# Input tokens in two halves ahead of the weights, and LayerNorm ahead of the weight splits, in a two-layer cross-attention kernel on 8 cores

## The chip, the cores and the metric

The kernel runs on the 8 cores of one Trainium2 chip. Each core computes 128 of the 1024 output tokens on its own (half of a sequence of 256) and needs the whole sequence for the first self-attention. No core talks to another. The metric is the device time in microseconds of the slowest core.

## What is computed

Two transformer layers follow each other. Each has a LayerNorm and self-attention, a LayerNorm and cross-attention on a context, and a LayerNorm and a feed-forward network, with residual sums. Layer 0 has 16 heads of 64, layer 1 has 16 heads of 8.

```python
# x (4, 256, 128), ctx (4, 256, 96)
# layer 0
h = layernorm(x);  x = attention(h, h, sa_wq, sa_wk, sa_wv, sa_wo) + x     # wq, wk, wv: 128 x 1024
h = layernorm(x);  x = attention(h, ctx, ca_wq, ca_wk, ca_wv, ca_wo) + x   # wk, wv: 96 x 1024
h = layernorm(x);  p = h @ ff_w1;  x = (p[..., :512] * gelu(p[..., 512:])) @ ff_w2 + x
# layer 1: the same two attentions with width 128, then
x = x + gelu(layernorm(x) @ mlp_w1.T) @ mlp_w2.T
```

## The kernel before

Everything is held in SBUF; each weight is loaded once, by one queue of DMAs that SP issues in a fixed order, and by a few from ACT and GpSimd. The compute engines each run a hand-written list of steps (`ORDER`, line 65), one list per engine, in strict order; a step waits on semaphores for what it needs. A step is named by its kind, a unit and an index. Units 0 and 1 are the self-attention of layer 0 for the token tiles 0 and 1, units 2 and 3 its cross-attention, units 4 and 5 the two attentions of layer 1.

The steps of the head, in which the change lies:

- `stat` (line 873): VectorE takes mean and variance of a token tile in three instructions, and GpSimd raises the variance to the power -0.5 (line 468). After the second tile's power GpSimd issues the load of the cross k weights into `wk_ca_hi` (line 471).
- `z` (line 883): VectorE normalises the tile; GpSimd then adds the bias row to the residual x (line 480). In unit 0 GpSimd waits there for the load of `rows`.
- `ln` (lines 534 and 886): TensorE transposes z; VectorE scales it, and in unit 0 splits it in a high part (rounded to fp32r) and a low part (the remainder).
- `wsplit` of unit 0: the self-attention's q and k weights come in four quarters, `wqk_f` (the memory of `probsT`). ACT copies a quarter to its high part (line 777), and VectorE (quarters 0 and 1, line 870) or GpSimd (quarters 2 and 3, line 481) subtracts it for the low part. `wsplit1` does the same for the cross k weights in two halves, on GpSimd (line 484); their fp32 copy lies in the memory of `V1[1]`, which GpSimd clears afterwards (line 492).
- `q` and `k` (line 547): three fp32r products per 128 columns (high by high, high by low, low by high). ACT rounds the result to a high part (line 784), and VectorE takes the low part (line 902).
- `ctx`: the context is transposed by TensorE and split likewise. `v` (line 599): an fp32 product. `SP`: scores of two blocks of heads. `S`: VectorE's maximum and ACT's exponential. `N`: VectorE's normalisation of the probabilities (line 928). `T`: their transposition by TensorE (line 673), copied to SBUF by ACT or VectorE. `PV`, `o`, `add`: values, output projection, residual sum.
- `warm` (line 528): TensorE multiplies a tile of ones into a bank that nobody reads. It is a fill-in where TensorE would stand idle.

Results of projections share two banks of PSUM in turn, so a projection waits until the one two before it has been taken out of its bank. SP's queue begins with x (both token tiles in one DMA, line 441), the identity, the context, the cross v weights and quarters 1 to 3; quarter 0 and the columns of constants are ACT's. In the input `wqk_sa` a quarter is a strip of 2 KB in each of 128 rows of 8 KB.

## Time and profile before

| | |
|---|---|
| median of 3 runs | 153.26 us (153.18 to 153.98) |
| the profiled execution's own time | 152.39 us |
| its span on the slowest core (core 1) | 149.7 us (all cores: 148.3 to 149.7) |
| busy on that core: PE, VectorE, ACT, GpSimd | 132.3, 102.6, 104.3, 20.2 us |
| moved by DMA | 8.79 MB |

The span runs from the first to the last instruction of a core; the time of an execution has some 3 us more around it. In the rows below PE is TensorE's matmuls, DVE is VectorE, POOL is GpSimd, and a letter q behind an engine's name is its sequencer, which issues DMAs. L878 is line 878 of the kernel. Each row of a timeline gives start and length in us; "x2" merges two instructions of a kind, and the bracket says how long the engine stood idle before and what released it. An fp32 matmul leaves two records, so a fill-in is two.

### The profile page before, as it was taken

Reading aid. Unit: us, or ns where it says so; the run is one execution under the profiler, and the core shown is the slowest. Engines: PE = TensorE matmul, PEld = TensorE weight load, DVE = VectorE, ACT = ScalarE, POOL = GpSimd, SP = SyncE. Lnnn points to the kernel's source line nnn. Section 1 sums busy time; section 2 is a strip of 40 time slices with the busy share of each in tenths; the row PEclk is TensorE's granted clock in tenths of the full one; section 3 lists DMA queues with packets and bytes.
Section 4 is the critical chain, followed back from the end, with each engine's and each line's share of the span. In section 5 each row is a group of like instructions: output and inputs, shape, how many; then the busy total and the mean of one; then the engine's idle time right before and its main releaser. Section 6 shows DMA issues by size and latency. Waiting matters only on the chain.

```text
span 149.1 us, 3653 instructions; the slowest of 8 cores (148.3 to 149.7 us)
## 1 busy us (share of the span) xinstructions
PE 133.2 (89%) x1252; PEld 110.5 (74%) x1252; DVE 101.8 (68%) x287; ACT 104.4 (70%) x324; POOL 19.9 (13%) x40
## 2 busy tenths in 40 slices
PE   7099977999999999999999999899979996899953
PEld 7067744878997789878888989788868784777742
DVE  0194729989898956979679972765987743689530
ACT  3116566889989798978998965286899913599612
POOL 3040197000000100020000030211002200010120
PEclk9999999999999999999999999999999999999999
DMA  3989999950000000000000000000000000000000
GB/s 85 196 239 309 251 339 314 372 182 2 4 0 0 4 0 4 0 0 2 4 0 4 0 2 0 4 0 0 0 7 0 0 4 0 0 0 7 2 0 18
DMA packets 4001, 8.79 MB, mean 59 GB/s; under 512 B 816, under 2 KB 1552, under 8 KB 3856
## 3 DMA queue, kind: packets, MB, share of 16 engines
q1 hardware_dynamic: 3584, 7.88, 18.2%
q0 software_dynamic: 112, 0.39, 1.2%
q10 hardware_dynamic: 288, 0.29, 0.9%
q8 instruction: 10, 0.16, 0.5%
q14 instruction: 7, 0.06, 0.1%
HBM read 8.50 MB, written 0.07 MB: 57 GB/s over the span
## 4 chain that ended last, share of the span: by engine, by line
PE 66%; ACT 10%; DVE 9%; issue 7%; DMA 4%; POOL 1%; SPq 1%; ACTq 0%; DVEq 0%; POOLq 0%
PE bank L673 11%; PE bank L701 10%; PE bank L642 9%; PE bank L726 6%; ACT probs L822 6%; PE bank L533 4%; DMA ctx_tokens<-in_ctx 4%; PE bank L608 4%; PE bank L753 3%; PE bank L597 3%; DVE probs L928 3%; PE bank L521 3%; PE bank L765 2%; DVE neg_max L920 2%; PE bank L573 2%
## 5 line engine op out<-in xcount | busy, mean ns | idle before, releaser
L822 ACT ACTIVATE probs<-bank,neg_max 128x256 f32<-128x256 f32 x96 | 45.4, 499 | 5.4 <-DVE neg_max L920 5.2
L920 DVE TENSOR_REDUCE neg_max<-bank 128x2 f32<-128x512 f32 x48 | 31.7, 682 | 5.1 <-PE bank L655 2.6
L673 PE MATMUL bank<-ident,probs 128*128 128x128 f32 x192 | 27.8, 277 | 0.9 <-DVE probs L928 0.9
L834 ACT ACTIVATE probsT<-bank 128x512 f32<-128x512 f32 x38 | 23.1, 619 | 3.9 <-PE bank L673 3.7
L673 PEld LDWEIGHTS bank<-ident,probs 128*128 128x128 f32 x192 | 21.4, 141 | 4.6 <-DVE probs L928 2.0
L928 DVE TENSOR_SCALAR probs<-probs,rd 128x256 f32<-128x256 f32 x64 | 21.5, 378 | 1.1
L822 ACT ACTIVATION_READ_ACCUMULATOR probs<-bank,neg_max 128x1 f32 x96 | 22.1, 231 | 0.0
L533 PE MATMUL bank<-ones 128*128 128x128 f32 x104 | 17.6, 305 | 1.1 <-DVE ones L865 1.1
L701 PE MATMUL bank<-probsT,v 128*64 128x128 f32 x256 | 17.5, 279 | 0.0
L468 POOL TENSOR_TENSOR rstd<-ve,half_neg 128x1 f32<-128x1 f32 x10 | 5.7, 575 | 82.4 <-DVE ve L882 82.4
L533 PEld LDWEIGHTS bank<-ones 128*128 128x128 f32 x104 | 15.5, 216 | 1.4 <-DVE ones L865 1.1
L701 PEld LDWEIGHTS bank<-probsT,v 128*64 128x64 f32 x256 | 13.6, 136 | 2.4 <-issue 1.2
L726 PE MATMUL bank<-wo_s,o_un 128*128 128x128 f32 x80 | 12.6, 291 | 0.0
L726 PEld LDWEIGHTS bank<-wo_s,o_un 128*128 128x128 f32 x80 | 10.1, 190 | 1.9 <-issue 1.1
L642 PE MATMUL bank<-k_hi,q_hi 64*128 64x256 f32 x64 | 10.8, 328 | 0.4 <-DVE q_lo L904 0.2
L642 PEld LDWEIGHTS bank<-k_hi,q_hi 64*128 64x128 f32 x64 | 6.2, 184 | 4.4 <-ACT probs L822 2.5
L642 PE MATMUL bank<-k_lo,q_hi 64*128 64x256 f32 x64 | 9.3, 278 | 0.0
L642 PE MATMUL bank<-k_hi,q_lo 64*128 64x256 f32 x64 | 9.2, 277 | 0.0
L904 DVE SCALAR_TENSOR_TENSOR k_lo<-bank,k_hi 128x512 fp32r<-128x512 f32 x8 | 5.5, 687 | 4.0 <-ACT k_hi L787 4.0
L840 ACT ACTIVATE o_un<-bank 128x256 f32<-128x256 f32 x16 | 6.5, 403 | 2.5 <-PE bank L701 2.5
L904 DVE SCALAR_TENSOR_TENSOR q_lo<-bank,q_hi 128x512 fp32r<-128x512 f32 x8 | 5.5, 687 | 3.8 <-ACT q_hi L787 3.8
L939 DVE COPY probsT<-bank 128x512 f32<-128x512 f32 x10 | 6.7, 683 | 1.2 <-PE bank L673 1.2
(105 smaller groups left out, 221.6 us busy)
## 6 DMA issues: line engine op xcount, KB each, us to landing
wo_s<-in_wo SPq DMA_DIRECT2D x1, 1024.0 KB, 15.7
probsT<-in_wqk_sa SPq DMA_DIRECT2D x3, 256.0 KB, 8.6
wv_sa_s<-in_wv_sa SPq DMA_DIRECT2D x1, 512.0 KB, 10.1
wq_ca_s<-in_wq_ca SPq DMA_DIRECT2D x1, 512.0 KB, 13.0
wo_s<-in_wo SPq DMA_DIRECT2D x1, 512.0 KB, 15.0
vcols<-in_vcols SPq DMA_DIRECT2D x1, 512.0 KB, 16.6
w_0s<-in_w SPq DMA_DIRECT2D x1, 512.0 KB, 16.2
wqk_sa_s<-in_wqk_sa SPq DMA_DIRECT2D x1, 512.0 KB, 16.9
```

The lines of the kernel that those rows point to most:

```text
L533: mm(pv_bank[:, 3 * P:4 * P], ones[:, 0:P], ones[:, 0:P], start=True, stop=True)
L642: last = mm(banks_of[half][:, j * S:(j + 1) * S], q_part[cross][rs, t, ts], k_part[cross][rs, t, :], start=(n == 0), stop=(n == 2))
L673: last = nc.tensor.transpose(t_bank[g % 2][:, kb * 256 + j * P:kb * 256 + (j + 1) * P], probs[:, g % 4, j, kb * P:(kb + 1) * P], ident[:, :])
L701: last = mm(pv_bank[HD0 * par:HD0 * (par + 1), j * P:(j + 1) * P], V0[cross][:, kb, h * HD0:(h + 1) * HD0], probsT[:, (g + par) % 4, kb, j ...
L726: last = mm(b[:, 0:D], o_un[:, k, :], w[:, cross, k, :], start=(k == 0), stop=(i == 3 and k == ks[-1]))
L822: last = fn(probs[:, g % 4, j, :], score_bank[score_bank_of(g)][:, j * S:(j + 1) * S], ACT.Exp, bias=neg_max[:, g % 4, j:j + 1], accum_out ...
L834: fn(probsT[:, g % 4, :, :].rearrange("p a b -> p (a b)"), t_bank[g % 2][:, :], ACT.Copy).then_inc(t_copied_act, 1)
L840: fn(o_un[:, 2 * i:2 * i + 2, :].rearrange("p a b -> p (a b)"), pv_bank[:, 0:2 * P], ACT.Copy).then_inc(o_copied, 1)
L904: nc.vector.scalar_tensor_tensor(part_of(task, 1), b[:, :].rearrange("p (a c) -> p a c", a=len_of(task)), SCALE0 if kind == "q" else 1.0, ...
L920: nc.vector.tensor_reduce(neg_max[:, g % 4, :], scores, AX.X, ALU.max, negate=True).then_inc(max_done, 1)
L928: last = nc.vector.tensor_scalar(probs[:, g % 4, j, :], probs[:, g % 4, j, :], rd[:, g % 4, j:j + 1], None, ALU.mult)
L939: nc.vector.tensor_copy(probsT[:, g % 4, :, :].rearrange("p a b -> p (a b)"), t_bank[g % 2][:, :]).then_inc(t_copied_dve, 1)
```

## The change

1. x is loaded in two DMAs of one token tile each: tile 1 first on SP's queue, tile 0 first on ACT's. Each has its own semaphore. ACT's queue then has the columns, and quarter 0 third.
2. The input `wqk_sa` is laid out so that each quarter is contiguous.
3. In VectorE's order both tiles' LayerNorm stands ahead of the splits of quarters 0 and 1; tile 1's statistics come first. TensorE transposes tile 1 first, has 13 fill-ins ahead of it (6 stood ahead of the context's transposition before) and 11 between LayerNorm and the context's transposition, which moves behind LayerNorm. v12 moves behind SP00.
4. GpSimd splits quarters 2 and 3 right after the statistics, ahead of the additions of the bias rows. The cross k weights are split by VectorE, one half after k02's low part, one ahead of S10. GpSimd clears `V1[1]` in a step of its own (`vclear10`), behind unit 1's statistics.
5. All four orders are written anew to the end. T00, T37 and T57 are copied by ACT in place of VectorE, T56 by VectorE in place of ACT. There are 57 fill-ins in place of 52: 32 instead of 11 up to SP01, 25 instead of 41 behind it (ahead of ln40 one instead of eight). In the feed-forward network ln21 comes ahead of down00, and a scaling of layer 1's q weights (`scale10`) moves into it.

The orders of ACT and VectorE are cut to their first lines here.

```diff
--- before.py
+++ after.py
@@ -64,38 +64,39 @@
 
 ORDER = {
     "pe": """
-        warm00 warm00 warm00 warm00 warm00 warm00 ctx10 warm00 warm00 ln00 warm00 ln01 v12 q00 k00 warm00 q01 k01 SP00 v01 v02
-        k02 warm00 SP01 q02 v00 T00 T01 k03 q03 PV00 SP02 T02 v03 k10 T03 SP03 k12 T04 PV01 SP10 k11 T05 k13 T06 PV02 SP11 o00
-        T07 T10 o01 o02 PV03 SP12 o03 T12 T11 v10 SP13 PV10 ln10 T13 v13 T14 q20 T15 PV11 SP20 o10 T16 q21 T17 SP21 PV12 o11
-        T20 PV13 SP22 o12 o13 T21 v11 SP23 T22 ln11 PV20 q30 q31 T23 T24 SP30 PV21 T25 o20 T26 SP31 PV22 T27 T30 SP32 PV23 o21
-        T31 T32 SP33 PV30 T33 T34 o22 o23 T35 PV31 T36 T37 PV32 ln20 o30 PV33 o31 o32 o33 gate00 up00 warm00 warm00 down00
-        ln21 gate01 up01 down01 k51 warm00 warm00 ln30 warm00 warm00 warm00 q40 q41 warm00 ln31 k40 k42 warm00 warm00 warm00
-        warm00 k43 warm00 warm00 k41 SP40 k50 warm00 SP41 vbias00 T40 T41 SP42 v40 vbias01 T42 R40 T43 v41 SP43 PV40 T44 T45
-        PV41 R42 R41 T46 T47 PV42 o40 R43 PV43 o41 o42 o43 warm00 warm00 warm00 warm00 warm00 warm00 warm00 warm00 ln40 warm00
-        warm00 q50 warm00 q51 SP50 warm00 warm00 warm00 warm00 v50 SP51 warm00 warm00 warm00 T51 warm00 T50 SP52 R50 warm00
-        T53 T52 SP53 PV50 T54 T55 R51 PV51 T56 R52 T57 PV52 o50 R53 PV53 o51 o52 o53 warm00 warm00 warm00 warm00 ln50 warm00
-        up10 warm00 up11 down10
+        warm00 warm00 warm00 warm00 warm00 warm00 warm00 warm00 warm00 warm00 warm00 warm00 warm00 ln01 warm00 ln00 warm00
+        warm00 warm00 warm00 warm00 warm00 warm00 warm00 warm00 warm00 warm00 ctx10 warm00 k00 warm00 q00 warm00 warm00 warm00
+        warm00 warm00 q01 k01 SP00 v12 v00 v02 SP01 q02 k02 warm00 T00 T01 q03 v01 SP02 k03 v03 T02 PV00 SP03 T03 k10 k11 T04
+        SP10 PV01 T06 T05 k12 k13 SP11 PV02 T07 o00 o01 o02 T10 SP12 PV03 v10 o03 T12 T11 SP13 PV10 T13 ln10 v11 q20 T14 T15
+        PV11 SP20 o10 T16 PV12 SP21 T17 q21 T20 o11 o12 T21 PV13 SP22 o13 T23 PV20 SP23 T22 ln11 v13 q30 T24 PV21 SP30 T25 o20
+        T26 q31 SP31 PV22 T27 T30 o21 SP32 PV23 T31 T32 SP33 PV30 T33 o22 T34 o23 T35 PV31 T36 T37 PV32 o30 ln20 PV33 o31 o32
+        o33 gate00 up00 ln21 warm00 warm00 warm00 warm00 down00 gate01 up01 down01 k51 ln30 q41 q40 ln31 k40 k42 k43 SP40 k41
+        warm00 warm00 k50 SP41 T40 T41 vbias00 SP42 v41 vbias01 T42 v40 R40 SP43 T43 PV40 R41 T44 T45 PV41 T46 R42 T47 PV42
+        o40 R43 PV43 o41 o42 o43 warm00 v50 ln40 warm00 warm00 warm00 q50 q51 SP50 warm00 warm00 warm00 warm00 warm00 warm00
+        SP51 warm00 warm00 warm00 T51 T50 SP52 R50 PV50 T52 T53 SP53 T54 R51 T55 R52 PV51 T56 T57 PV52 o50 R53 PV53 o51 o52
+        o53 warm00 warm00 warm00 ln50 warm00 warm00 up10 up11 down10
     """,
     "act": """
-        wsplit00 ctx10 wsplit01 v12 q00 k00 wsplit03 q01 k01 wsplit02 v01 S00 k02 v02 S01 q02 v00 T01 S02 q03 k03 S03 T02 S04
-        PV00 v03 k10 T03 S05 S06 T04 PV01 k12 S07 T05 S10 k11 T06 PV02 k13 S11 T07 S12 PV03 T10 S13 S14 T11 S15 T12 v10 T13
...
+        wsplit00 ctx10 wsplit01 k00 q00 wsplit02 q01 k01 wsplit03 v12 S00 v00 v02 S01 q02 k02 S02 q03 T00 v01 S03 T01 k03 S04
+        S05 v03 T02 PV00 S06 T03 k10 T04 k11 S07 S10 PV01 k12 T05 T06 S11 PV02 S12 k13 T07 S13 PV03 T10 S14 T11 v10 S15 T12
...
     """,
     "dve": """
-        stat00 stat01 z00 wsplit00 z01 ln00 ln01 wsplit01 q00 k00 q01 ctx10 k01 S00 S01 k02 N00 N01 q02 S02 T00 S03 N02 k03
-        q03 S04 N03 N04 S05 S06 k10 N05 S07 N06 k12 S10 S11 N07 k11 N10 k13 scale11 S12 N11 S13 N12 S14 S15 N13 add00 stat10
...
+        stat01 stat00 z00 z01 ln00 ln01 wsplit00 wsplit01 k00 q00 q01 k01 S00 S01 N00 ctx10 S02 N01 q02 k02 wsplit10 S03 q03
+        N02 S04 S05 k03 N03 N04 S06 S07 N05 N06 wsplit11 S10 k10 k11 N07 N10 S11 k12 S12 N11 N12 S13 k13 S14 N13 S15 add00
...
     """,
     "pool": """
-        stat00 stat01 z00 z01 wsplit02 wsplit10 wsplit03 wsplit11 stat10 stat11 z10 stat20 z11 z20 stat21 z21 stat30 stat31
-        z31 z30 R40 R42 R41 R43 stat40 R50 R51 R52 R53 z40 stat50 z50
+        stat00 stat01 wsplit02 wsplit03 z00 stat10 vclear10 z01 stat11 z11 z10 stat20 z20 stat21 stat30 z21 stat31 z30 z31 R40
+        R41 R42 R43 stat40 z40 R50 R51 R52 R53 stat50 z50
     """,
 }
 
@@ -138,7 +139,9 @@
     if kind == "ln":
         return [("side_ready", "pe", 1), ("h32_ready", "dve", 1)] + ([("h_hi_ready", "dve", 1), ("h_lo_ready", "dve", 1)] if u == 0 else [])
     if kind == "wsplit":
-        return [("w_hi_ready", "act", 1), ("w_lo_" + splitter(i), splitter(i), 1)] if u == 0 else [("ca_lo_ready", "pool", 1)]
+        return [("w_hi_ready", "act", 1), ("w_lo_" + splitter(i), splitter(i), 1)] if u == 0 else [("ca_lo_ready", "dve", 1)]
+    if kind == "vclear":
+        return [("consts_set", "none", 1)]
     if kind == "T":
         engine = copier(BLOCKS * u + i)
         return [("t_ready", "pe", 1), ("t_copied_" + engine, engine, 1)]
@@ -365,7 +368,8 @@
             o_copied, x_ready, bias_ready, gelu, act0_ready, act1_ready, q_scaled, rd_spread, r_ready, o_scaled)}
         assert set(counts.total) <= set(sems)
         consts_set, ones_set = sem("consts_set"), sem("ones_set")
-        x_loaded, consts_loaded, rows_loaded, ctx_loaded = sem("x_loaded"), sem("consts_loaded"), sem("rows_loaded"), sem("ctx_loaded")
+        x_loaded = [sem(f"x{tt}_loaded") for tt in range(TT)]
+        consts_loaded, rows_loaded, ctx_loaded = sem("consts_loaded"), sem("rows_loaded"), sem("ctx_loaded")
         wqk_loaded = [sem(f"wqk_sa{j}_loaded") for j in range(4)]
         wk_ca_loaded, wk_ca_hi_loaded, wq_ca_loaded = sem("wk_ca_loaded"), sem("wk_ca_hi_loaded"), sem("wq_ca_loaded")
         stored = sem("stored")
@@ -438,12 +442,12 @@
         with nc.Block() as block:
             @block.sync
             def _(sp):
-                sp.dma_start(X[:, :, :], x_in.rearrange("(t p) d -> p t d", p=P)).then_inc(x_loaded, 16)
+                sp.dma_start(X[:, 1, :], x_in[P:2 * P, :]).then_inc(x_loaded[1], 16)
                 sp.dma_start(full(ident), ident_in).then_inc(consts_loaded, 16)
                 sp.dma_start(C[:, :, :], ctx_in.rearrange("(t p) d -> p t d", p=P)).then_inc(ctx_loaded, 16)
                 sp.dma_start(full(wv0[1]), wv0_ca).then_inc(w_loaded["wv0c"], 16)
                 for j in range(1, 4):
-                    sp.dma_start(wqk_f[:, j, :, :], wqk_sa[:, j, :, :]).then_inc(wqk_loaded[j], 16)
+                    sp.dma_start(wqk_f[:, j, :, :], wqk_sa[j, :, :, :]).then_inc(wqk_loaded[j], 16)
                 sp.dma_start(full(wv0[0]), wv0_sa).then_inc(w_loaded["wv0"], 16)
                 sp.dma_start(full(rows), rows_in).then_inc(rows_loaded, 16)
                 sp.dma_start(wk_ca_f, wk_ca).then_inc(wk_ca_loaded, 16)
@@ -481,15 +485,10 @@
                     elif kind == "wsplit" and u == 0:
                         pool.wait_ge(w_hi_ready, nth(w_hi_ready, *task))
                         nc.gpsimd.tensor_tensor(wqk_lo[:, i, :, :], wqk_f[:, i, :, :], wqk_hi[:, i, :, :].bitcast(F32), ALU.subtract).then_inc(w_lo_pool, 1)
-                    elif kind == "wsplit" and u == 1:
-                        pool.wait_ge(wk_ca_loaded, 16)
-                        pool.wait_ge(wk_ca_hi_loaded, 16)
-                        cs = slice(i * 512, (i + 1) * 512)
-                        nc.gpsimd.tensor_tensor(wk_ca_lo[:, cs], wk_ca_f[:, cs], wk_ca_hi[:, cs].bitcast(F32), ALU.subtract).then_inc(ca_lo_ready, 1)
-                        if i == 1:
-
-                            pool.wait_ge(ca_lo_ready, nth(ca_lo_ready, *task))
-                            nc.gpsimd.memset(V1[1][:, :, :, :], 0.0).then_inc(consts_set, 1)
+                    elif kind == "vclear":
+
+                        pool.wait_ge(ca_lo_ready, nth(ca_lo_ready, "wsplit", 1, 1))
+                        nc.gpsimd.memset(V1[1][:, :, :, :], 0.0).then_inc(consts_set, 1)
                     elif kind == "N":
                         g = BLOCKS * u + i
                         pool.wait_ge(rd_ready, nth(rd_ready, *task))
@@ -767,8 +766,9 @@
 
             @block.scalar
             def _(act):
-                act.dma_start(wqk_f[:, 0, :, :], wqk_sa[:, 0, :, :]).then_inc(wqk_loaded[0], 16)
+                act.dma_start(X[:, 0, :], x_in[0:P, :]).then_inc(x_loaded[0], 16)
                 act.dma_start(full(cols), cols_in).then_inc(consts_loaded, 16)
+                act.dma_start(wqk_f[:, 0, :, :], wqk_sa[0, :, :, :]).then_inc(wqk_loaded[0], 16)
                 fn = nc.scalar.activation
                 for task in order["act"]:
                     kind, u, i = task
@@ -870,9 +870,14 @@
                     if kind == "wsplit" and u == 0:
                         dve.wait_ge(w_hi_ready, nth(w_hi_ready, *task))
                         tt_op(wqk_lo[:, i, :, :], wqk_f[:, i, :, :], wqk_hi[:, i, :, :].bitcast(F32), ALU.subtract).then_inc(w_lo_dve, 1)
+                    elif kind == "wsplit" and u == 1:
+                        dve.wait_ge(wk_ca_loaded, 16)
+                        dve.wait_ge(wk_ca_hi_loaded, 16)
+                        cs = slice(i * 512, (i + 1) * 512)
+                        tt_op(wk_ca_lo[:, cs], wk_ca_f[:, cs], wk_ca_hi[:, cs].bitcast(F32), ALU.subtract).then_inc(ca_lo_ready, 1)
                     elif kind == "stat":
                         if u == 0:
-                            dve.wait_ge(x_loaded, 16)
+                            dve.wait_ge(x_loaded[i], 16)
                         else:
                             dve.wait_ge(x_ready, nth(x_ready, *x_update(u, i)))
                         nc.vector.bn_stats(stats[:, i, :], X[:, i, :]).then_inc(stats_done, 1)
@@ -987,7 +992,7 @@
     f = lambda name: np.asarray(i[name])
     a = {}
     q, k = (f(f"L0_xattn_sa_w{c}").reshape(D, 4, 256) for c in "qk")
-    a["wqk_sa"] = np.stack([q, k], 2)
+    a["wqk_sa"] = np.stack([q, k], 2).transpose(1, 0, 2, 3)
     a["wq_ca"], a["wk_ca"] = f("L0_xattn_ca_wq"), f("L0_xattn_ca_wk")
     a["wv0_sa"], a["wv0_ca"] = f("L0_xattn_sa_wv"), f("L0_xattn_ca_wv")
     a["wo0"] = np.stack([f(f"L0_xattn_{k}_wo").reshape(8, P, D) for k in ("sa", "ca")]).transpose(2, 0, 1, 3)
```

## Rows read from the trace of the kernel before

**Rows 1.** The page: busy time by engine, and TensorE's 40 slices in tenths.

```profile
PE 132.3 (88%) x1252; PEld 109.5 (73%) x1252; DVE 102.6 (69%) x287; ACT 104.3 (70%) x324; POOL 20.2 (14%) x40
...
PE   7049997899999999999999999899989996799953
```

**Rows 2.** Timeline, 8 to 10 us: start, length, engine, line, operation, [idle before].

```profile
8.58 0.29 DVE L878 BATCH_NORM_STATS2 stats<-x_res 128x6 f32<-128x128 f32 x1 [7.58 <-DMA x_res<-in_x]
...
9.20 0.28 DVE L878 BATCH_NORM_STATS2 stats<-x_res 128x6 f32<-128x128 f32 x1
9.43 1.09 POOL L468 TENSOR_TENSOR rstd<-ve,half_neg 128x1 f32<-128x1 f32 x2 [7.71 <-DVE ve L882]
```

**Rows 3.** The same timeline, 11 to 14 us.

```profile
11.73 0.63 ACT L779 ACTIVATE wqk_sa_hi<-probsT 128x512 fp32r<-128x512 f32 x1 [0.72 <-DMA probsT<-in_wqk_sa]
...
13.12 0.29 DVE L898 TENSOR_TENSOR h_lo<-h,h_hi 128x128 fp32r<-128x128 f32 x1
13.33 0.69 DVE L872 TENSOR_TENSOR wqk_sa_lo<-probsT,wqk_sa_hi 128x512 fp32r<-128x512 f32 x1
...
13.56 0.36 PE L521 MATMUL bank<-h_hi,wqk_sa_hi 128*128 128x256 f32 x1
```

**Rows 4.** DMA issues: line, count, KB each, us from issue to landing.

```profile
probsT<-in_wqk_sa ACTq DMA_DIRECT2D x1, 256.0 KB, 7.5
...
x_res<-in_x SPq DMA_DIRECT2D x1, 128.0 KB, 7.8
...
out<-x_res SPq DMA_DIRECT2D x1, 64.0 KB, 1.6
```

**Rows 5.** Windows: stretch, busy us by engine, granted clock, DMA share, GB/s.

```profile
0.00:4.00 4.00, 2.93 (x12) 2.63 (x12) 0.17 (x1) 1.28 (x1) 1.19 (x6) 1.00 0.51 82
24.00:28.00 4.00, 2.49 (x16) 1.59 (x15) 3.96 (x8) 1.45 (x4) 2.14 (x2) 1.00 1.01 331
```

**Rows 6.** Timeline of PE: q01, SP00 and k10 begin.

```profile
15.92 0.39 PE L521 MATMUL bank<-h_hi,wqk_sa_hi 128*128 128x256 f32 x1 [0.24 <-DVE q_lo L904]
...
17.77 0.39 PE L642 MATMUL bank<-k_hi,q_hi 64*128 64x256 f32 x2
...
31.76 0.69 PE L521 MATMUL bank<-c_hi,wk_ca_hi 96*128 96x256 f32 x1
```

**Rows 7.** Timeline of POOL: z00 and z01, quarter 2, cross k, quarter 3.

```profile
18.06 1.06 POOL L480 TENSOR_TENSOR x_res<-x_res,rows 128x128 f32<-128x128 f32 x2 [6.90 <-DMA rows<-in_rows]
19.08 1.26 POOL L483 TENSOR_TENSOR wqk_sa_lo<-probsT,wqk_sa_hi 128x512 fp32r<-128x512 f32 x1
21.36 1.28 POOL L488 TENSOR_TENSOR wk_ca_lo<-v,wk_ca_hi 96x512 fp32r<-96x512 f32 x1 [1.02 <-DMA wk_ca_hi<-in_wk_ca]
22.60 1.29 POOL L483 TENSOR_TENSOR wqk_sa_lo<-probsT,wqk_sa_hi 128x512 fp32r<-128x512 f32 x1
```

**Rows 8.** Timeline of DVE on core 0.

```profile
6.42 0.29 DVE L878 BATCH_NORM_STATS2 stats<-x_res 128x6 f32<-128x128 f32 x1 [5.41 <-DMA x_res<-in_x]
...
21.73 0.69 DVE L904 SCALAR_TENSOR_TENSOR k_lo<-bank,k_hi 128x512 fp32r<-128x512 f32 x1 [3.25 <-ACT k_hi L787]
```

**Rows 9.** Timeline of DVE on core 1: the k_lo of quarter 2.

```profile
22.13 0.69 DVE L904 SCALAR_TENSOR_TENSOR k_lo<-bank,k_hi 128x512 fp32r<-128x512 f32 x1 [1.54 <-ACT k_hi L787]
```

**Rows 10.** Line 928 at 20 to 30, then 40 to 92 us: min/median/max ns.

```profile
L928 DVE TENSOR_SCALAR probs<-probs,rd x6: 334/640/1349, 22.9 to 29.4; 128x256 f32<-128x256 f32 x6
...
L928 DVE TENSOR_SCALAR probs<-probs,rd x50: 347/352/357, 39.9 to 86.9; 128x256 f32<-128x256 f32 x50
```

**Rows 11.** Timeline of PE: fill-ins of ones, first and late transpositions.

```profile
1.06 2.93 PE L533 MATMUL bank<-ones 128*128 128x128 f32 x12 [1.06 <-DVE ones L865]
9.66 0.66 PE L545 MATMUL bank<-ident,ctx_tokens 128*96 128x128 f32 x2 [5.68 <-DMA ctx_tokens<-in_ctx]
...
121.89 1.95 PE L533 MATMUL bank<-ones 128*128 128x128 f32 x16
...
143.90 0.30 PE L539 MATMUL bank<-ident,z 128*128 128x128 f32 x1 [1.40 <-DVE z L885]
```

19 lines of the change are left out of this document (10 added, 9 removed).

## Prediction

> **What bounds the kernel now.** I read the page first, then the timeline of the head, the DMA issues, and one group of lines for the slowed steps. All stages after the head are TensorE's: PE is busy for 88% of the span, and from about 30 us on nearly every slice of it is full [rows 1]. The head is not. On core 1, the slowest, nothing computes between the first fill-ins and the landing of x: the statistics start at 8.58, after 7.58 us of waiting for that DMA, although x is the first of SP's transfers [rows 2]. LayerNorm then takes until 13.41 (h_lo's start 13.12 and its 0.29), and the first projection q00 starts at 13.56 [rows 3]. The first scores SP00 start at 17.77 and the first cross k product k10 at 31.76 [rows 6].
>
> There is a second binder in the head, which one sees by holding two cores side by side. Core 0 has its x at 6.42, 2.16 us ahead of core 1, yet its k_lo of the third weight quarter starts at 21.73 against 22.13: its VectorE has sat idle for 3.25 us there, core 1's for 1.54 [rows 8, 9]. So 1.8 us of the 2.16 us lead were lost to something that doesn't follow x. It is GpSimd's queue: z00 and z01 wait 6.90 us for the bias rows, and behind them stands the split of quarter 2 (19.08), then the cross k split, waiting for its own DMA (21.36), then quarter 3 (22.60) [rows 7]. Making x faster alone would therefore bring little; the change takes away both.
>
> **x first, in halves.** Issue to landing is 7.8 us for x, 128 KB, and 1.6 us for the output store, 64 KB, on a quiet queue [rows 4]; these bound the landing of the halves: 0.75 + 1.6 = 2.4 us to 8.5 us. In the first 4 us the engines move 82 GB/s x 4 = 328 KB [rows 5], while what will then lie ahead of any weight is 128 KB of x, 64 KB of ident and 29 KB of cols. What shared the engines with x before was the first weight quarter, on ACT's queue from the first moment (7.5 us to landing [rows 4]). I take 4.0 us, near the lower end, as 221 KB fit into those 328 KB. The price is on ACT's queue: the quarter's issue moves behind x and cols, about 1 us; at its old 7.5 us it lands at 9.2, and its hi copy of 0.63 [rows 3] then ends at 9.9, just when the split needs it.
>
> The Trainium skill, "DMA: Bandwidth & Descriptors", section "Issuing engines are not separate DMA queues", says that transfers of all issuing engines run on the same 16 DMA engines, and that two issuers save only issue time. By that rule the second queue gives x nothing beyond one issue, and only the order behind x can help; the sum where order doesn't help either is rival A.
>
> **LayerNorm ahead of the splits.** From x: GpSimd's first power starts 0.85 us after the first statistics, the second tile's statistics come 0.62 after the first's (9.20 against 8.58) [rows 2], and the first power now stands behind both: X + 1.47. From the first power to the end of h_lo it was 13.41 - 9.43 = 3.98 [rows 2, 3]. In this lay the split of quarter 0, 0.69 [rows 3]; it goes, and I credit 0.35 of its 0 to 0.69. TensorE now turns tile 1 first, with a fill-in between, while VectorE still wants tile 0 first; a fill-in is two of the records that took 2.93 / 12 = 0.244, the transposition one [rows 11], so 0.4 to 0.7, taken 0.55. LayerNorm ends at X + 1.47 + 3.98 - 0.35 + 0.55 = X + 5.65. Split 0 now follows it, 0.69, and 0.15 to the first product as before: k00 at X + 6.5 = 10.5, against 13.56. So the path after x grows by 1.5 us, and x pays 4.5.
>
> From q00 to SP00 it was 17.77 - 13.56 = 4.2 [rows 3, 6]; the same four products stand there, so SP00 could start at 14.7. Against it stands quarter 1: ACT waits for it ahead of k00's evacuation, and VectorE splits it ahead of k00's low part. Before, it had landed when its copy started, 11.73 [rows 3]. Unchanged, it gives 11.73 + 0.63 + 0.69 for the split, 0.69 for k_lo (a step of the same width [rows 9]): q01 at 13.8, and SP00 1.85 later, as from 15.92 to 17.77 [rows 6]: 15.7. GpSimd's own load of the cross k weights (384 KB) is issued right behind the powers, so it moves forward with x and shares engines with the quarters; at 82 to 331 GB/s [rows 5] it could push them by 1.2 us and more (17.0 with 1.3). Contiguous quarters and fewer bytes ahead of them pull the other way. I take 14.8, next to the 14.7 of the chain, since x and the first quarter no longer lie in each other's way: 3.0 us gained, with ends 0.8 (17.0) and 3.8 (14.0).
>
> **GpSimd's queue without the rows' wait.** In the stretch from SP00 to k10, 14.0 us before, two things go: core 1's 1.54 us idle for the chain through GpSimd [rows 9], and the slowing of the first normalisations. These took up to 1.35 us a step at 22.9 to 29.4 and a steady 0.352 later [rows 10], and the slow ones ran while GpSimd was splitting [rows 7]: the first pair lost up to 2 x (1.349 - 0.352) = 2.0 to it, of which I take 1.7. What comes in: v12, whose place was ahead of q00 before: two passes of 512 columns, 8 x 0.122 = 0.98 by the fill-ins' 1.95 / 16 [rows 11]; the cross split on VectorE, 0.69; and GpSimd's z00 and z01, together 1.06 [rows 7], which may now meet the first normalisation, 0 to 1.06, taken 0.5. Sum: 1.54 + 1.7 - 0.98 - 0.69 - 0.5 = 1.1 gained (0.3 to 1.9). The new wait on VectorE is that for the cross k weights; behind it are queued the max of SP01's second half, q03's low part and a normalisation, for which ACT's exp and TensorE's transpositions wait. Both copies had landed by 21.36 [rows 7]. VectorE got to k02's low part, which precedes the wait, 4.4 us after SP00 (22.13 - 17.77) [rows 6, 9], now at the earliest 14.8 + 4.4 = 19.2; with a normalisation and two more steps ahead of it nearer 21.4. So 0 to 2.2, taken at nothing; each us that the load comes later than that costs one.
>
> The Trainium skill, "SBUF — State Buffer", section "SBUF: two separate sides", says why such steps slow: VectorE and GpSimd share a port pair that one of them locks for a whole instruction, also against a VectorE step with two SBUF inputs while GpSimd reads SBUF. The slow normalisations agree; by it the quarter splits on VectorE, too, could wait for GpSimd's split of 1.26, which speaks against the 0.69 above, and the sum would be 0.6 less.
>
> **Later stages.** The second cross split adds 0.69 to VectorE where TensorE sets the pace: 0 to 0.69, taken 0.3. The memset of V1[1] now follows unit 1's power on GpSimd, with z01 and a further power behind it, beside normalisations: 0 to 0.7, taken 0.1. The rest of the orders: fewer fill-ins, LayerNorm of the feed-forward earlier, a weight scaling moved into it, four transposed copies on the other engine. No row shows the balance; I take 0 and one VectorE step of 0.69 [rows 3] either way.
>
> **Sum.** 3.0 + 1.1 - 0.3 - 0.1 = 3.7 us. The profiled execution took 152.39 with a span of 149.7; its span becomes 146.0 and its time 148.7. The median of the runs is 0.87 above that execution, so 153.26 - 3.7 = 149.6.
>
> **Rivals.**
> A, x is no sooner: the landing is set by the DMA engines' start or by one late engine. Core 0 had x at 6.42 with the same queue [rows 8], so engines differ; against it, the 328 KB. With only one issue's 0.4 saved, X is 8.1, k00 14.6, 1.0 later than before, 4.1 later than forecast; the GpSimd part stays: 153.6.
> B, the weights bind: quarters as late as before, or later by GpSimd's load, SP00 at 17.0, 2.2 later: 151.8. For it: quarter 1 was just in time for its copy [rows 3], and its engines are still loading at full rate when the stage needs them (331 GB/s at 24 to 28 us) [rows 5].
> C, the fill-ins bind. Their records take 0.244 in the first 4 us and 0.122 later [rows 11]: the lower and the upper level, 1.2 and 2.4 GHz, though the granted clock of the first stretch is given as 1.00 [rows 5]. Thirteen fill-ins now stand ahead of the first transposition and eleven between it and k00: at the upper level 11 x 0.244 = 2.7 us, which VectorE hides; at the lower 5.4. After a start at 1.06 the first thirteen end at 7.4 at the lower level, the transpositions at 8.3, ctx10 starts at 13.7 and k00 at 14.3: 3.8 later, 153.4. Against it: q00 ran fast [rows 3] after a busy stretch that began only at 9.66 [rows 11].
> D, slower: later stages lose fill-ins (8 become 1 ahead of ln40), and TensorE falls back to the lower level. A gap of 1.40 us ahead of ln50 was followed by no slow records [rows 11]. Where it decides: the low level lasted at least 2.93 us at the start, so one fall costs at least 1.5; it must happen at three of the gaps (ln30, ln40, ln50) to turn the sign: 149.6 + 4.5 = 154.1.
>
> **Chances.** Forecast 0.74; A 0.04, B 0.11, C 0.06, D 0.05. About 0.5% (0.77 us) is what a measurement here can tell from no change. Faster: forecast and B, 0.85; same: most of A and C, 0.07; slower: D and the rest, 0.08. The bounds of the terms run from 3.8 + 1.9 + 0.7 = 6.4 gained to 0.8 + 0.3 - 0.7 - 0.7 - 0.7 = 1.0 lost; all at one end is unlikely, so 147.2 (6.1 gained) to 152.4, which takes in B and leaves out A, C and D.
>
> **What would show it.** Statistics should start at about 4 us, k00 at 10.5, SP00 at 14.8; GpSimd's quarter splits before 17 with no wait for rows; first normalisations near 0.35 each; k10 near 27.7. After that the two traces should run in parallel. Statistics later than 6 us, a long ACT wait for quarter 1 or VectorE's for the cross weights, or half-rate products at 10 to 14 us would make the forecast wrong.

## The result, and the profile after

The changed kernel takes 147.0 us (146.67 to 147.38) beside 153.52 for the kernel before: a ratio of 0.958, 95% interval 0.954 to 0.962. In a second set it took 147.77 (0.964, 0.960 to 0.969); the ten executions have a median of 147.3. A few executions of some kernels, in which one die ran slower at a lower granted clock or which lay more than 1.5% above the kernel's fastest, are left out of all times and ratios here. Forecast were 149.6 and 147.2 to 152.4: the direction is right, the gain is 6.5 us (5.5 in the second set) against 3.7, and the recorded median lies 0.2 below the range. The profiled execution took 147.38 with a span of 145.4, on core 0.

The page of the changed kernel, for [rows 1]:

```profile
PE 131.8 (91%) x1262; PEld 109.8 (75%) x1262; DVE 100.6 (69%) x287; ACT 104.6 (72%) x326; POOL 17.5 (12%) x38
...
PE   7899999999999999999999998977999956899773
```

TensorE's work is the same; the thin slices at the start are gone. The timeline of the changed kernel, core 0, for [rows 2, 3, 6, 7]:

```profile
3.21 0.29 DVE L883 BATCH_NORM_STATS2 stats<-x_res 128x6 f32<-128x128 f32 x1 [2.21 <-DMA x_res<-in_x]
...
4.67 1.07 POOL L472 TENSOR_TENSOR rstd<-ve,half_neg 128x1 f32<-128x1 f32 x2 [2.94 <-DVE ve L887]
...
9.93 0.36 PE L520 MATMUL bank<-h_hi,wqk_sa_hi 128*128 128x256 f32 x1 [0.19 <-issue]
...
10.99 0.63 ACT L779 ACTIVATE wqk_sa_hi<-probsT 128x512 fp32r<-128x512 f32 x1 [0.79 <-DMA probsT<-in_wqk_sa]
...
13.21 1.28 POOL L487 TENSOR_TENSOR wqk_sa_lo<-probsT,wqk_sa_hi 128x512 fp32r<-128x512 f32 x1 [6.83 <-ACT wqk_sa_hi L779]
...
14.62 0.38 PE L641 MATMUL bank<-k_hi,q_hi 64*128 64x256 f32 x2
...
15.91 1.26 POOL L487 TENSOR_TENSOR wqk_sa_lo<-probsT,wqk_sa_hi 128x512 fp32r<-128x512 f32 x1 [1.43 <-ACT wqk_sa_hi L779]
...
18.33 0.45 POOL L484 TENSOR_TENSOR x_res<-x_res,rows 128x128 f32<-128x128 f32 x1 [1.15 <-DMA rows<-in_rows]
18.43 0.77 DVE L933 TENSOR_SCALAR probs<-probs,rd 128x256 f32<-128x256 f32 x2
...
22.67 0.68 DVE L877 TENSOR_TENSOR wk_ca_lo<-v,wk_ca_hi 96x512 fp32r<-96x512 f32 x1
...
29.44 0.36 PE L520 MATMUL bank<-c_hi,wk_ca_hi 96*128 96x256 f32 x1
```

On the slowest core (core 0 here, core 1 before) x is there at 3.21 instead of 8.58, the first product at 9.93 instead of 13.56, SP00 at 14.62 instead of 17.77. From SP00 to o00 TensorE has no idle stretch above 0.15 us on any core but core 0, which has one of 0.28; before, every core had one or two, 0.8 to 2.5 us in all. GpSimd's splits of quarters 2 and 3 no longer stand behind the wait for the rows, and the first pair of normalisations takes 0.77 us together instead of up to 1.35 each [rows 10]. VectorE's split of the cross k weights waits for nothing.

The table gives when a step starts, as the median of the eight cores' own timelines in each kernel's profiled execution, then the median time and the ratio to the kernel before, which took 153.1 to 153.5 in the six comparisons. "k00" is the first product of the q and k weights, which is q00 in the orders of before (before, E4, E8 to E10, E15). In these T07 stands behind o00, in the others ahead of it; what that does to the o00 column is told with E13. E1 to E17 are told below.

```
                                 x      k00    SP00   o00    gate00  time    ratio [95%]
before                           7.31   12.25  16.83  41.21  91.53   153.52
after                            3.12    9.79  14.22  37.49  86.75   147.00  0.958 [0.954, 0.962]
after, second set                2.91   10.18  14.52  37.87  87.12   147.77  0.964 [0.960, 0.969]
E1  after, x's loads undone      5.04   11.39  15.74  39.02  88.27   148.92  0.972 [0.968, 0.976]
E2  after, x whole but first     3.60    9.96  14.31  37.58  86.83   147.27  0.961 [0.957, 0.964]
E3  after, quarters strided      2.97   10.70  15.77  39.11  88.37   149.47  0.974 [0.970, 0.979]
E4  before + loads               3.12   11.39  15.97  39.92  90.50   152.72  0.997 [0.993, 1.000]
E5  after, all loads undone      7.49   15.90  20.25  43.51  92.77   154.12  1.007 [1.003, 1.010]
E6  after, split 0 first         2.89   14.57  18.91  42.19  91.45   152.37  0.995 [0.992, 0.999]
E7  after, context first         3.10   15.19  19.54  42.80  92.05   152.67  0.995 [0.991, 0.999]
E8  E4 + VectorE's order         3.04   11.96  17.16  40.86  91.45   153.36  1.002 [0.998, 1.006]
E9  E8 + PE's order in the head  3.29    9.34  13.79  40.16  90.73   152.28  0.994 [0.990, 0.998]
E10 E4 + GpSimd's order          3.00   11.68  16.45  40.53  91.11   153.67  0.999 [0.995, 1.004]
E11 after, rows ahead of splits  2.89    9.78  14.18  38.70  87.97   148.34  0.972 [0.966, 0.978]
E12 after, cross k on GpSimd     2.87    9.72  14.09  38.67  87.92   148.93  0.974 [0.968, 0.981]
E13 after, middle of before      2.83   10.10  14.45  37.71  87.44   148.01  0.967 [0.963, 0.972]
E14 after, tail of before        2.90    9.52  13.96  37.22  86.47   147.43  0.963 [0.959, 0.968]
E15 before + fill-ins            7.48   12.56  16.54  41.56  91.85   153.43  1.002 [0.998, 1.006]
E16 after + fill-ins             3.08   10.02  14.37  37.63  86.88   147.65  0.963 [0.959, 0.967]
E17 E14 + fill-ins               2.95    9.64  13.98  37.25  86.50   147.24  0.961 [0.955, 0.966]
```

### The profile page after: what moved, and what is told of

Read it like the earlier page. It is cut to its first block, busy times and chain, and to the rows that moved or that the text cites. A ratio compares the mean times of both kernels' runs of the same rounds, so it can differ in the third digit from the quotient of the medians.

```text
span 145.4 us, 3657 instructions; the slowest of 8 cores (143.1 to 145.4 us)
## 1 busy us (share of the span) xinstructions
PE 131.8 (91%) x1262; PEld 109.8 (75%) x1262; DVE 100.6 (69%) x287; ACT 104.6 (72%) x326; POOL 17.5 (12%) x38
## 2 busy tenths in 40 slices
DMA packets 4018, 8.81 MB, mean 61 GB/s; under 512 B 832, under 2 KB 1568, under 8 KB 3872
## 4 chain that ended last, share of the span: by engine, by line
PE 68%; DMA 9%; issue 7%; ACT 5%; DVE 5%; SPq 2%; POOL 1%; ACTq 0%; DVEq 0%; POOLq 0%
PE bank L672 15%; PE bank L700 11%; PE bank L641 9%; DMA wv_sa_s<-in_wv_sa 9%; PE bank L725 6%; PE bank L607 4%; PE bank L764 3%; ACT probs L822 3%; PE bank L572 2%; PE bank L705 2%; PE bank L654 2%; PE bank L752 2%; PE bank L532 2%; PE bank L520 2%; PE bank L596 1%
## 5 line engine op out<-in xcount | busy, mean ns | idle before, releaser
L834 ACT ACTIVATE probsT<-bank 128x512 f32<-128x512 f32 x40 | 24.4, 619 | 2.2 <-PE bank L672 2.2
L933 DVE TENSOR_SCALAR probs<-probs,rd 128x256 f32<-128x256 f32 x64 | 19.9, 353 | 1.1
L532 PE MATMUL bank<-ones 128*128 128x128 f32 x114 | 16.9, 296 | 1.1 <-DVE ones L865 1.1
L929 DVE RECIPROCAL rd<-den 128x2 f32<-128x2 f32 x32 | 5.1, 160 | 3.6 <-ACT probs L822 3.4
L538 PE MATMUL bank<-ident,z 128*128 128x128 f32 x10 | 2.9, 295 | 4.6 <-DVE z L890 4.3
```

The costliest lines, as they stand in the source:

```text
L532: mm(pv_bank[:, 3 * P:4 * P], ones[:, 0:P], ones[:, 0:P], start=True, stop=True)
L834: fn(probsT[:, g % 4, :, :].rearrange("p a b -> p (a b)"), t_bank[g % 2][:, :], ACT.Copy).then_inc(t_copied_act, 1)
L933: last = nc.vector.tensor_scalar(probs[:, g % 4, j, :], probs[:, g % 4, j, :], rd[:, g % 4, j:j + 1], None, ALU.mult)
```

## The experiments

### The loads one by one (E1 to E3)

```diff
 E1
-sp.dma_start(X[:, 1, :], ...)    # and on ACT: X[:, 0, :], cols, quarter 0
+sp.dma_start(X[:, :, :], ...)    # and on ACT: quarter 0, cols
 E2
-sp.dma_start(X[:, 1, :], ...)    # and on ACT: X[:, 0, :], cols, quarter 0
+sp.dma_start(X[:, :, :], ...)    # and on ACT: cols, quarter 0
 E3
-np.stack([q, k], 2).transpose(1, 0, 2, 3)    # wqk_sa[j, :, :, :]
+np.stack([q, k], 2)                          # wqk_sa[:, j, :, :]
```

> The changed kernel with one thing undone: x is one transfer on SP's queue again, and ACT's queue starts with the first weight quarter, as before; the quarters stay contiguous and all orders stay changed. Theory (the order of the loads is what made x early): the first statistics come at 7 to 8.5 us, k00 at 13.5 to 15, since the path from x to k00 is 6.5 us in the changed orders, and the time is 3.5 to 5 us above the changed kernel's, about 151. Rival (contiguous quarters alone freed the transfer engines for x): statistics at 4 to 5 us and the time within 1 us of the changed kernel's.

> The changed kernel with x as one transfer on SP's queue; ACT's queue starts with cols and then the first quarter, so x still has nothing of weight beside it. Theory (order alone): statistics at 3.2 to 4 us, time within 0.6 us of the changed kernel's. Rival (halves on two queues are needed): statistics a microsecond or more later than 3.2, time 1 us or more above the changed kernel's.

> The changed kernel with the quarters laid out as before (each partition's quarter in four strips of 1 KB a row pitch apart), all else changed. Theory (order alone made the head earlier): statistics and k00 unchanged within 0.3 us, time within 0.7 us of the changed kernel's. Rival (contiguity makes the quarters land in time): the copy of quarter 1 starts 1 us or more later than 11.0, SP00 with it, time 148 to 149.

(In E3 a quarter is one strip of 2 KB in each row of 8 KB, not four of 1 KB.) E1 came out between its two theories: with contiguous quarters alone x comes at 5.04, so order gives the other 1.9 us; the time rises by 1.9 (1.7 against the median of ten), as k00 follows x by 6.35 us there and by 6.67 in the changed kernel. For x itself order would be enough: in E3, with strided quarters, it comes at 2.97. E2: x comes 0.5 to 0.7 us later in one piece, but in the time two queues bring nothing that can be measured (147.27). Below are a row of the DMA issues on core 0 for E2, then two for E3; on core 0 of the changed kernel the half of x on ACT's queue has 2.8, quarter 0 has 6.8 and the other quarters have 8.7:

```profile
x_res<-in_x SPq DMA_DIRECT2D x1, 128.0 KB, 2.8
```

```profile
probsT<-in_wqk_sa SPq DMA_DIRECT2D x3, 256.0 KB, 10.4
...
probsT<-in_wqk_sa ACTq DMA_DIRECT2D x1, 256.0 KB, 8.3
```

E3's rival holds: x is as early as ever, but strided quarters land later after their issue and bind: as the median of the eight cores 7.2 instead of 6.2 us on ACT's queue and 9.9 instead of 7.7 on SP's. On core 3 of E3 the timeline has VectorE idle ahead of both splits:

```profile
10.21 0.63 ACT L779 ACTIVATE wqk_sa_hi<-probsT 128x512 fp32r<-128x512 f32 x1 [6.80 <-DMA probsT<-in_wqk_sa]
...
10.88 0.69 DVE L872 TENSOR_TENSOR wqk_sa_lo<-probsT,wqk_sa_hi 128x512 fp32r<-128x512 f32 x1 [2.01 <-ACT wqk_sa_hi L779]
...
13.57 0.69 DVE L872 TENSOR_TENSOR wqk_sa_lo<-probsT,wqk_sa_hi 128x512 fp32r<-128x512 f32 x1 [2.00 <-ACT wqk_sa_hi L779]
```

Part of the price is TensorE's clock on two cores: from 12.0 to 14.5 us the granted clock is 0.59 on core 3 and 0.50 on core 5, and 1.00 on the other six.

### Loads alone, orders alone (E4, E5)

E4 is the kernel before with items 1 and 2 of the change, E5 the changed kernel with the edits of E1 and E3 together.

> The kernel before with only the loads changed (x in halves first on two queues, first quarter third on ACT's queue, contiguous quarters); every order of work is as before. Theory (the prediction's: faster x alone brings little, since GpSimd's wait for the bias rows holds the cross k split): statistics near 3.5 us, SP00 2.5 to 4 us earlier than before, but the split of quarter 2 on GpSimd still near 18 to 19 us and k10 only 0.3 to 1 us earlier; time 152.5 to 153. Rival (the loads alone are the gain): k10 2.5 us or more earlier, time 149.5 to 150.5.

> The changed kernel with every load as before (x whole on SP's queue, the first quarter ahead of cols on ACT's queue, strided quarters): only the orders of work and the place of the cross k splits are changed. Theory (in the head loads and orders need each other; in the changed orders k00 comes 6.6 us and SP00 11 us after x, and x is at 7.3 again): SP00 near 18.3, k10 near 32.7, later than before, of which the middle gives back about 1.1 us; time 152 to 153. Rival (the orders carry the gain by themselves, since the loads alone gave 0.6 us): SP00 no later than before, time 147.5 to 149.

Neither half is worth much by itself: the loads give some 0.5 us, and the orders alone make the kernel 0.7% slower. Together they give 6 us. E4's theory was right on the size and wrong on the place. The timeline of core 2 in E4:

```profile
4.44 0.34 DVE L887 TENSOR_SCALAR z<-x_res,mv,rstd 128x128 f32<-128x128 f32 x1
7.65 0.69 DVE L874 TENSOR_TENSOR wqk_sa_lo<-probsT,wqk_sa_hi 128x512 fp32r<-128x512 f32 x1 [2.86 <-ACT wqk_sa_hi L781]
8.26 0.34 DVE L887 TENSOR_SCALAR z<-x_res,mv,rstd 128x128 f32<-128x128 f32 x1
```

The first tile is normalised at 4.44; the second stands behind the split of quarter 0, for which VectorE waits 2.86 us.

### The waits in line ahead of LayerNorm (E6 to E9)

```diff
 E6, VectorE
-stat01 stat00 z00 z01 ln00 ln01 wsplit00 wsplit01
+stat01 stat00 z00 wsplit00 z01 ln00 ln01 wsplit01
 E7, PE: ctx10 from ahead of k00 to behind the sixth fill-in
 E8, E4 with VectorE
-stat00 stat01 z00 wsplit00 z01 ln00 ln01 wsplit01
+stat00 stat01 z00 z01 ln00 ln01 wsplit00 wsplit01
 E9, E8 with PE (and v12 behind wsplit02 on ACT)
-warm00 x6 ctx10 warm00 warm00 ln00 warm00 ln01 v12 q00 k00 warm00 q01 k01 SP00
+warm00 x13 ln00 warm00 ln01 warm00 x11 ctx10 q00 k00 warm00 q01 k01 SP00 v12
```

> The changed kernel with one thing undone in VectorE's order: the split of quarter 0 stands between z00 and z01 and that of quarter 1 behind the LayerNorms, as before. Theory (every in-order queue that meets a late DMA ahead of LayerNorm holds the whole head): z01 waits for ACT's copy of quarter 0, which ends at 8.8 to 9.6 us; k00 at 11.4 to 12 instead of 9.8, time 148.3 to 149. Rival (the split has to be done ahead of k00 anyway, so its place is free): k00 within 0.5 us of 9.8, time 146.8 to 147.5.

> The changed kernel with one thing undone in PE's order: the transposition of the context (ctx10), which waits for the context's DMA, stands ahead of both LayerNorm transpositions, behind six fill-ins, as before. Theory: PE stands at ctx10 until 7.5 to 8.5 us, and seven fill-ins and both transpositions follow; LayerNorm's transpositions come 2 us or more later than 6.3 us, k00 at 11.5 to 12.5, the clock of some cores falls to 0.50 after the idle stretch, time 148.5 to 150. Rival (the context lands early enough, since x and the quarters no longer stand in its way): k00 within 0.5 us of 9.8, time 146.8 to 147.5.

> The kernel before with the changed loads and one further edit: in VectorE's order both LayerNorms stand ahead of the splits of quarters 0 and 1 (z00 z01 ln00 ln01 wsplit00 wsplit01 instead of z00 wsplit00 z01 ln00 ln01 wsplit01). GpSimd, ACT and PE keep their orders. Theory (with the loads alone, VectorE's wait of 2.9 us for the split of quarter 0 stood ahead of z01 and held LayerNorm; this wait is what kept early x from helping): k00 near 10, SP00 near 14.5, but k10 only near 29 since GpSimd's queue still waits for the rows; time 151.5 to 152. Rival 1 (nothing is gained until GpSimd's queue is changed too): SP00 within 0.5 us of 16.0 and time 152.8. Rival 2 (this wait is the whole of it): k10 near 27.5 as the median of the cores, time 150 to 150.5.

> The kernel before with four edits of the head and nothing else: the changed loads; VectorE's LayerNorms ahead of the splits of quarters 0 and 1; on PE the transposition of the context behind both LayerNorm transpositions, with 13 and 11 fill-ins ahead of the one and of the other; and v12 behind SP00 on PE and ACT. GpSimd's order, the cross k splits on GpSimd, middle and tail are as before. Theory (the three waits that stand in order ahead of the first projection, x, VectorE's for quarter 0 and PE's for the context, have to go together): k00 near 10, SP00 near 14.4, k10 about 1.2 us later than in the changed kernel's reckoning since GpSimd still waits for the rows; the middle and the fall-back of the clock stay; time 149.5 to 150.5. Rival (GpSimd's queue binds as hard as the others): SP00 near 14.4 but k10 no earlier than 30, time 151.5 to 152.5.

E6 and E7 undo one step of one queue each and lose 5 of the 6 us, far more than was expected. E6 shows why. The timeline of its core 0, then of its core 7:

```profile
7.76 0.69 DVE L872 TENSOR_TENSOR wqk_sa_lo<-probsT,wqk_sa_hi 128x512 fp32r<-128x512 f32 x1 [2.57 <-ACT wqk_sa_hi L779]
...
9.27 2.62 PE L532 MATMUL bank<-ones 128*128 128x128 f32 x22
...
12.08 0.36 PE L520 MATMUL bank<-h_hi,wqk_sa_hi 128*128 128x256 f32 x1
...
9.89 0.47 PE L538 MATMUL bank<-ident,z 128*128 128x128 f32 x1 [3.84 <-DVE z L890]
...
10.80 4.70 PE L532 MATMUL bank<-ones 128*128 128x128 f32 x22
```

Core 0 pays the 2 us that were forecast (k00 at 12.08), and so do two others (11.83 and 12.10). On core 7 TensorE stood idle for 3.84 us, its granted clock was 0.50 to 0.54 from 9.0 to 15.5 us (the lower level, 1.2 GHz), and the eleven fill-ins behind the transposition took 4.70 us instead of 2.62; ctx10, ACT's copy of quarter 1 and k00 (15.69) stand behind them. Five of the eight cores went this way, with eleven fill-ins in 3.69 to 4.70 us and k00 at 14.21 to 15.69. In E7 TensorE idles 3.1 to 4.7 us for the context on every core; the seven fill-ins behind ctx10 (3.19 us on core 7), both transpositions and twelve more fill-ins then stand ahead of k00, which comes 6.5 to 7.4 us behind ctx10. In E6, 3.8 of the eight cores have a mean clock at or under 0.98 per execution, in E5 5.4, in the changed kernel 0.3.

E8 gave nothing (E4 took 152.72, E8 153.36), for a third wait stood in line. Core 1 of E8:

```profile
4.83 0.35 DVE L887 TENSOR_SCALAR z<-x_res,mv,rstd 128x128 f32<-128x128 f32 x1 [0.19 <-POOL rstd L469]
...
7.46 0.66 PE L546 MATMUL bank<-ident,ctx_tokens 128*96 128x128 f32 x2 [3.47 <-DMA ctx_tokens<-in_ctx]
...
9.31 0.41 DVE L893 TENSOR_SCALAR h<-bank,cols 128x128 f32<-128x128 f32 x1 [4.13 <-PE bank L540]
```

Both tiles are ready at 5.2, but PE's next step is the context's transposition. E9 takes that away too: SP00 comes at 13.79, ahead of the changed kernel's, and yet the time is 152.3, as its rival had it: of the 3.0 us by which SP00 is ahead of the kernel before, 1.05 are left at o00. Core 1 of E9 shows where the rest goes:

```profile
17.76 0.86 POOL L482 TENSOR_TENSOR x_res<-x_res,rows 128x128 f32<-128x128 f32 x2 [11.81 <-DMA rows<-in_rows]
18.59 1.25 POOL L485 TENSOR_TENSOR wqk_sa_lo<-probsT,wqk_sa_hi 128x512 fp32r<-128x512 f32 x1
...
21.56 0.69 DVE L907 SCALAR_TENSOR_TENSOR k_lo<-bank,k_hi 128x512 fp32r<-128x512 f32 x1 [3.63 <-ACT k_hi L790]
...
22.36 2.39 DVE L931 TENSOR_SCALAR probs<-probs,rd 128x256 f32<-128x256 f32 x2
```

k_lo of quarter 2 waits 3.63 us at the end of the chain through GpSimd, and two normalisations beside GpSimd's splits take 2.39 us; TensorE stands idle for 1.14 us ahead of k02 and for 0.90 ahead of T00. That is the prediction's second binder. (v12, some 1.0 us, also stands behind SP00 in E9 and ahead of it before.)

### GpSimd's queue (E10 to E12)

```diff
 E10, E4 with GpSimd
-stat00 stat01 z00 z01 wsplit02 wsplit10 wsplit03 wsplit11
+stat00 stat01 wsplit02 wsplit03 z00 z01 wsplit10 wsplit11
 E11, GpSimd
-stat00 stat01 wsplit02 wsplit03 z00 stat10 vclear10 z01
+stat00 stat01 z00 z01 wsplit02 wsplit03 stat10 vclear10
 E12: wsplit10 and wsplit11 from VectorE's order to GpSimd's, behind wsplit03
```

> The kernel before with the changed loads and, on GpSimd alone, the splits of quarters 2 and 3 moved ahead of both normalised inputs z00 and z01; VectorE's, ACT's and PE's orders and the cross k splits on GpSimd as before. Theory (the prediction's second term: GpSimd's wait for the bias rows held the early part): GpSimd's split of quarter 2 near 14, k10 1 us earlier than with the loads alone (28.6 against 29.6 as the median of the cores), time 151.5. Rival (VectorE's and PE's own orders hold the head, GpSimd's queue only follows): k10 within 0.3 us of 29.6, time within 0.4 us of that with the loads alone, 152.8.

> The changed kernel with one thing undone on GpSimd: both normalised inputs z00 and z01, which wait for the bias rows, stand again ahead of the splits of quarters 2 and 3. Theory (the prediction's second term, 1.1 us with ends of 0.3 and 1.9): SP00 unchanged, k10 1 to 2 us later, time 148 to 149. Rival (with the cross k splits gone from GpSimd its queue has enough room): time within 0.4 us of the changed kernel's, 147.0 to 147.5.

> The changed kernel with the cross k splits on GpSimd again, behind those of quarters 2 and 3 and ahead of z00; all other orders stay. Theory (the prediction's 0.69 per split on VectorE in a stretch that VectorE does not bind, against GpSimd's slower split that shares its time with the normalisations): time 147.0 to 147.8, the first normalisations slower than now, up to 1.3 us each. Rival 1 (the place of the cross splits carries much of the gain): k10 1 us or more later, time 148.2 or more. Rival 2 (VectorE is the bound there and is relieved): 146.0 to 146.6.

E10 gave nothing, since VectorE and PE hold the head earlier; it was even 0.9 us slower than E4, which neither of its theories had, and why is open. In the changed kernel the same step is worth 1.2 us at o00 (E11), and the cross splits are worth as much (E12). In the main it is one mechanism, not two: either edit lays a split of GpSimd beside the first normalisations. E11's core 0, then E12's:

```profile
17.68 2.58 POOL L487 TENSOR_TENSOR wqk_sa_lo<-probsT,wqk_sa_hi 128x512 fp32r<-128x512 f32 x2
...
18.11 2.29 DVE L933 TENSOR_SCALAR probs<-probs,rd 128x256 f32<-128x256 f32 x2
```

```profile
17.46 2.59 POOL L491 TENSOR_TENSOR wk_ca_lo<-v,wk_ca_hi 96x512 fp32r<-96x512 f32 x2 [1.23 <-DMA v<-in_wk_ca]
...
17.47 2.73 DVE L937 TENSOR_SCALAR probs<-probs,rd 128x256 f32<-128x256 f32 x2
```

The pair takes 2.29 and 2.73 us against 0.77. The next pair on VectorE's queue is late by that, and TensorE waits 0.76 and 1.26 us for it ahead of T01. On four cores of E11 TensorE also waits 0.2 to 0.7 us ahead of k02, for which GpSimd's split of quarter 2 now comes later.

### The middle and the tail (E13, E14)

E13 is the changed kernel with all engines' orders of before from ln10 to k51, E14 with those from k51 on.

> The changed kernel with the order of before from the first LayerNorm of unit 1 to the k projection k51, on all engines (fill-ins, the copy of T37 on VectorE, the place of both scalings and of the v projections among them); head and tail stay changed. Theory (the reordered middle is worth the 1.1 us that the prediction left at nothing): from o00 to gate00 it takes 50.3 us as before instead of 49.3, time 148.0 to 148.4. Rival (the middle is faster because GpSimd's and VectorE's work of the head no longer reaches into it, whatever its order): 49.3 from o00 to gate00, time within 0.4 us of the changed kernel's, 147.0 to 147.5.

> The changed kernel with the order of before from the second layer's first cross k projection k51 on, on all engines, with the fill-ins that stood there before (8 ahead of ln40 and 4 ahead of ln50 instead of 1 and 3). Theory (the reordered tail is worth nothing either way, as the prediction has it): time within 0.4 us of the changed kernel's, 146.7 to 147.5, k51 to stat50 as now (42.1 us against 42.3 before). Rival 1 (part of the gain that the prediction missed lies here): time 147.8 or more. Rival 2 (the removed fill-ins let TensorE's clock fall in the last stages, and before's tail avoids it): fewer cores with a mean clock under 0.995, time 146.0 to 146.5.

From o00 to gate00 the kernel before takes 50.32 us, and so do the others with its orders (E4, E8, E9, E10, E15: 50.3 to 50.6); the changed kernel takes 49.26, and so do all with its orders there, whatever their head (E1 to E3, E5 to E7, E11, E12: 49.2 to 49.3). E13 takes 49.7 (time 148.0). But only half of the 1.06 us is a gain, for the two stretches don't hold the same work: the order of before has T07 behind o00, the changed one (and E13) ahead of it. Core 1 of the kernel before, then of the changed one:

```profile
42.07 0.71 PE L726 MATMUL bank<-wo_s,o_un 128*128 128x128 f32 x4
42.62 1.04 PE L673 MATMUL bank<-ident,probs 128*128 128x128 f32 x8
```

```profile
36.64 0.66 PE L672 MATMUL bank<-ident,probs 128*128 128x128 f32 x4
37.13 1.50 PE L725 MATMUL bank<-wo_s,o_un 128*128 128x128 f32 x12
```

T07 takes 0.49 us from its start to that of o00. On the same work the median core is thus 4.2 us ahead at o00, not 3.7, and the stretch to gate00 gives 0.6. E13 loses 0.45 of these 0.6, so this much is the order from ln10 on; TensorE's idle time in the stretch is 0.44 us before, 0.41 in E13 and 0.15 in the changed kernel. The tail is worth nothing that can be measured (E14; from k51 to stat50 42.18 us, after 42.14, before 42.27).

### The clock (E15 to E17 and the second set)

```diff
 E15: 20 more fill-ins ahead of ctx10 in the kernel before
 E16: ahead of ln40 5 fill-ins instead of 1, ahead of ln50 9 instead of 3, ahead of SP50 3 instead of none
 E17: E14 with 9 fill-ins instead of 4 ahead of ln50, and 2 instead of 1 behind it
```

> The kernel before with twenty more fill-in products ahead of the transposition of the context, so that TensorE isn't idle while it waits for x and the context; nothing else changed. Theory (in most executions some core lets its granted clock fall to 0.50 after the idle stretch of the head, as core 6 did from 7.7 to 14.5 us, and this core ends last): cores whose mean clock is at or under 0.977 become rare, time 0.5 to 1 us under before, 152.3 to 152.8. Rival (the falls that count are those in the last stages, or none): time within 0.3 us of before, or up to 0.5 us longer, since the added products delay the transpositions.

> The changed kernel itself once more, unchanged, beside the kernels below. Theory (the gain of 6.5 us against the forecast of 3.7 is made of about 4.6 us of earlier work on an undisturbed core, some 0.4 us outside the span, and the rest from fewer and shorter falls of TensorE's clock to 0.50 on the core that ends last): 146.7 to 147.4, execution minus longest span 1.9 to 2.0 us against 2.1 to 2.4 before, at most one core per run with a mean clock under 0.98 against two to three before. Rival (the first four executions were lucky): 147.6 to 148.5.

> The changed kernel with more fill-in products where TensorE waits in the second layer: 5 instead of 1 ahead of ln40, 9 instead of 3 ahead of ln50 (where it idles 1.62 us for z each time), and 3 new ones ahead of SP50 (1.29 us idle). Theory (the core that ends last is the one whose clock falls to 0.50 after these waits, which made the last eight products take 2.07 instead of 1.16 us): hardly any core under 0.995, longest span 144 to 144.6, time 146.0 to 146.5. Rival 1 (the falls come anyway): 146.7 to 147.4. Rival 2 (the added products delay the transpositions that they stand ahead of): 147.5 or more.

> The changed kernel with the order of before from k51 on (as in the run of the tail alone, 147.4) and 9 instead of 4 fill-ins ahead of ln50, one more behind it. Theory (with that tail the only core that still ends late is one whose clock falls to 0.50 after the wait of 1.39 us ahead of ln50, so that the last eight products take 1.91 instead of 1.16 us; the added fill-ins cover the wait): mean clock of every core at 0.995 or more in most executions, longest span 143.8 to 144.4, time 145.7 to 146.4. Rival (the fall comes from the wait for the final activations too, which no fill-in covers): 147.2 to 147.5 as without them.

The last products of the feed-forward network show the price of a fall at the end: core 0 of the changed kernel, whose granted clock is 0.50 there, and core 4, where it stays at 1.00.

```profile
140.99 2.07 PE L764 MATMUL bank<-w_1s,hidden 128*128 128x128 f32 x8
...
140.43 1.16 PE L764 MATMUL bank<-w_1s,hidden 128*128 128x128 f32 x8 [0.27 <-ACT hidden L860]
```

Yet the theory fell. The second set's 147.77 lies where its rival put it: the first four executions were on the short side by some 0.5 us, though what lies around the span (1.91 us) and the clocks are as the theory has them. E15 cuts the cores at or under 0.98 from 2.1 per execution to 0.8 and the time stays; as its added fill-ins also put o00 0.35 us later in the profile, it does not give the price of these falls. E16 and E17 came at 147.65 and 147.24, not at 146. In E17 every core of the profiled execution has a mean clock of 1.00, and the longest span is still 144.9, on the core whose x came last (3.36). So in that execution it is the head that picks the core which ends last, and none of these versions measurably beats the changed kernel.

## Where the prediction was right, and where it failed

**The head.** Forecast for the slowest core were x at 4.0, k00 at 10.5, SP00 at 14.8; measured 3.21, 9.93, 14.62. So x gave more than forecast and the way from x to SP00 took back most of it. The 3.0 forecast for SP00 were 3.15 on the slowest cores and 2.6 as the median. By o00 the median core is 4.2 us ahead on the same work, against 3.0 + 1.1. That the sum fits is partly luck: k10, forecast at 27.7, came at 29.44, since SP03 and T03 (1.3 us) now stand ahead of it, which the prediction did not see in its own order of steps; even with these 1.3 only 3.6 of the 4.1 us are there at k10. GpSimd's splits came before 17 us without a wait for the rows, and VectorE had no wait for the cross weights, as forecast.

**What carries it.** "Making x faster alone would therefore bring little" was right (E4: some 0.5 us), but the reason was incomplete. Two waits stood in line ahead of GpSimd's, VectorE's for quarter 0 and PE's for the context, and the prediction, which reckoned the path as it would be after, did not see that each of them alone would have held it. That x would come early "as 221 KB fit into those 328 KB", by order, holds: with strided quarters it comes at 2.97 (E3). But contiguity, which was given no size, is what brings the quarters in time (SP00 is 1.55 us later without it, E3), and alone it would have brought x to 5.04 (E1). Rival B is, in part, what strided quarters bring, and rival C's fill-ins at the lower clock are what E6 shows.

**GpSimd.** 1.1 us were forecast, with the slowing of the first normalisations as its larger part; E11 measures 1.2, most of it by that slowing. The 0.69 charged for the first cross split on VectorE was a cost in a stretch that VectorE doesn't bind: TensorE had no idle stretch there. With both splits back on GpSimd o00 comes 1.2 later (E12). No run prices the 0.3 for the second split by itself.

**Queues and ports.** The rule of the Trainium skill, "DMA: Bandwidth & Descriptors", "Issuing engines are not separate DMA queues", agrees with E2: in the time, one queue is as good as two. The rule of the Trainium skill, "SBUF — State Buffer", "SBUF: two separate sides", agrees with the pairs of 2.29, 2.39 and 2.73 us beside GpSimd's splits; no run here shows what locks.

**The steps that failed.** Of the 2.6 us between 149.6 and 147.0, half lie between the two profiled executions (148.7 forecast, 147.38 measured: 0.6 in the span, 0.7 around it) and half in the step from them to the medians. First, of the later stages, "No row shows the balance; I take 0": on the same work the stretch from o00 to gate00 gives 0.6 us, of which 0.45 are shown to be the order (E13), where 0.3 + 0.1 of loss were charged; "After that the two traces should run in parallel" is wrong by that. At up10 the median core is 4.92 us ahead instead of 3.7; falls of the clock at the end take some back, and the longest span of the profile is 4.3 shorter. A further part lies outside the span, which the prediction left as it was: 2.38 us around it before, 1.92 after as the median (2.7 and 2.0 in the two profiles), and 1.9 to 2.0 wherever the changed orders stand but for E12 with 2.09; its cause is open. Second, "The median of the runs is 0.87 above that execution, so 153.26 - 3.7": the offset was carried over to the changed kernel, whose median is 0.4 below its profiled execution. The profiled execution of before was among its shorter ones, with a longest span of 149.7, where the executions of the six comparisons have a median of 150.9; for the changed kernel 145.4 is the median of ten. So 5.5 us of span are gained from median to median, and 4.3 between the two profiles. Why the other executions of before are longer is not shown: 2.1 of their cores have a mean clock at or under 0.98, against one in the profiled execution and 0.3 in the changed kernel, which would fit, but E15 did not bear it out.

Rival D came in part: clocks fall at the end on some cores, at about 0.9 us each, but not at three gaps, and the sign was never near.

## What to carry to other kernels

Engines with a fixed order hide waits behind one another: undone one by one, five edits moved o00 by 4.7 (E6), 5.3 (E7), 1.5 (E1), 1.6 (E3) and 1.2 us (E11), where all together gave 4.2 on the same work, and added step by step (E4, E8 to E10) they gave 1.3 at most. (Of E6's 4.7 the wait itself is 2.3, by its cores whose k00 came at 12; the rest is fill-ins that ran at the lower clock.) Before you price a wait, follow every queue from the late transfer to the first product and list the waits that stand in line there; then change them together, and test by undoing. A mark for comparing two orders must have the same work ahead of it in both. Carry a profiled execution's gain to a median only with the spread of several executions of the kernel before.

## What was not expected of the hardware

A quarter of 256 KB whose 128 strips of 2 KB lie 8 KB apart took 7.2 us from issue to landing on ACT's queue and 9.9 on SP's (medians of the eight cores of E3; 8.3 and 10.4 on core 0), against 6.2 and 7.7 (6.8 and 8.7) for the same strips end to end, with the same number of packets (4018). It also holds up what lands beside it: x, 128 KB, took 5.6 to 8.0 us beside strided quarters (E5) and 3.2 to 4.6 beside contiguous ones in the same order of loads (E1). And fill-ins meant to keep the clock up can hold a kernel: behind an idle stretch of 3.84 us the same 22 records took 4.70 us instead of 2.62.
